# Layer 0 as a pipeline of four-head slots, with scores in row groups and the softmax quotient between mask and clip

### What does this kernel compute?

```python
q = (query @ Wq + bq).reshape(B, Qlen, H, hd).transpose(0, 2, 1, 3)
k = (key_in @ Wk + bk).reshape(B, Klen, H, hd).transpose(0, 2, 1, 3)
v = (key_in @ Wv + bv).reshape(B, Klen, H, hd).transpose(0, 2, 1, 3)
scores = jnp.einsum('bhqd,bhkd->bhqk', q, k) / jnp.sqrt(jnp.float32(hd))
scores = ALPHA * (scores * mask) + (1.0 - ALPHA) * scores
scores = jnp.clip(scores, -SCORES_CLAMP, SCORES_CLAMP)
attn = jax.nn.softmax(scores, axis=-1)
context = jnp.einsum('bhqk,bhkd->bqhd', attn, v).reshape(B, Qlen, D)
resid = query + context @ Wo + bo
mu = jnp.mean(resid, axis=-1, keepdims=True)
var = jnp.mean(jnp.square(resid - mu), axis=-1, keepdims=True)
return (resid - mu) * jax.lax.rsqrt(var + LN_EPS) * gamma + beta
```

### Which lines change?

The rows of layer 0 are cut in 64 slots of four heads (or of 128 output tokens), and in each turn of one loop every engine works on slots at fixed distances: the scores of slot t-1, the query of slot t, the projection of slot t-7 and the weighing of slot t-2 on TensorE. Queries are no longer split and keys no longer padded: the four heads of a slot are four plain float32 matmuls, each over its own 32 rows of the array, into four banks. VectorE masks four heads in one instruction, divides the slot two before, and clips the four heads in another; ScalarE takes their exponential in one. The layer norm's subtraction and scaling, and all high parts of the input, are made on ScalarE. The keys' stage writes one array of keys in place of two. The bank that takes queries, values, sums and projections is one each, where two alternated before.

```diff
-                    w.wait_ge(k0_low, b - 1)
-                    e.tensor_tensor(k0f[:], ps[:, 2, 0:KT * KV_TILE].rearrange("p (m t) -> p m t", m=KT),
-                                    bk[:].unsqueeze(2).broadcast_to([P, KT, KV_TILE]), ALU.add).then_inc(k0_biased.sem, 1)
-                    w.wait_ge(k0_high, b)
-                    w.wait_ge(k0l_stored, b - 1)
-                    e.tensor_tensor(k0s[1][:], k0f[:], k0s[0][:].bitcast(F32), ALU.subtract).then_inc(k0_low.sem, 1)
+                    w.wait_ge(k0_stored, b - 1)
+                    e.tensor_tensor(k0s[:], ps[:, 2, 0:KT * KV_TILE].rearrange("p (m t) -> p m t", m=KT),
+                                    bk[:].unsqueeze(2).broadcast_to([P, KT, KV_TILE]), ALU.add).then_inc(k0_ready.sem, 1)
...
+    SLOTS = rows * KT
+    MASK, WEIGH, DIVIDE, PROJECT, SUM, NORM, SQUARE = 1, 2, 3, 7, 8, 12, 13
+    END = SLOTS + SQUARE + 3
+    QR, PR, XR, RR, YR = 2, 2, 4, 6, 4
...
+        qt = sb("qt", [P, QR, S])
+        kt = sb("kt", [P, 2, KT, C])
+        v = sb("v", [C, 2, D])
+        m_in, mf = sb("m_in", [C, S]), sb("mf", [C, 2, S])
+        pt = sb("pt", [C, PR, HPT, S])
+        rd, nr, cn = sb("rd", [P, S]), sb("nr", [P, S]), sb("cn", [P, S])
+        cs = [sb(f"c{h}", [P, 2, KT, S], F32R) for h in "hl"]
...
+            def score(i):
+                b, m = divmod(i, KT)
+                w.wait_ge(keys_loaded[b % 2], b // 2)
+                w.wait_ge(q_ready, i)
+                w.wait_ge(masked, i - 1)
+                for j in range(HPT):
+                    part = slice(j * HD0, (j + 1) * HD0)
+                    done = e.matmul(ps[0:C, j, :], kt[part, b % 2, m, :], qt[part, i % QR, :], start=True, stop=True)
+                done.then_inc(scored.sem, 1)
+
+            def query(i):
+                b, m = divmod(i, KT)
+                for k in range(KT):
+                    w.wait_ge(wq_low, k)
+                    w.wait_ge(x_low, b * KT + k)
+                    w.wait_ge(q_ready, i - 1)
+                    done = mm3(e, ps[:, QUERY, :], [w_[:, k, m * P:(m + 1) * P] for w_ in wq], [x_[:, b % 2, k, :] for x_ in xs], k == 0, k == KT - 1)
+                done.then_inc(q_summed.sem, 1)
+
+            def weigh(i):
+                b, m = divmod(i, KT)
+                w.wait_ge(values_loaded[b % 2], b // 2)
+                w.wait_ge(ones_set)
+                w.wait_ge(exped, i)
+                w.wait_ge(divided, i - 1)
+                for j in range(HPT):
+                    h = HPT * m + j
+                    e.matmul(ps[j * HD0:(j + 1) * HD0, VALUE, :], v[:, b % 2, h * HD0:(h + 1) * HD0], pt[:, i % PR, j, :], start=True, stop=True)
+                for j in range(HPT):
+                    done = e.matmul(ps[j * HD0:(j + 1) * HD0, TOTAL, :], ones[:], pt[:, i % PR, j, :], start=True, stop=True)
+                done.then_inc(weighed.sem, 1)
+
+            def project(i):
+                b, q = divmod(i, TQ)
+                w.wait_ge(summed, i - 1)
+                for k in range(KT):
+                    w.wait_ge(wo_low, k)
+                    w.wait_ge(c_low, b * KT + k)
+                    done = mm3(e, ps[:, OUT, :], [c_[:, b % 2, k, q * P:(q + 1) * P] for c_ in cs], [w_[:, k, :] for w_ in wo], k == 0, k == KT - 1)
+                done.then_inc(projected.sem, 1)
+
+            for t in range(END):
+                if 0 <= t - MASK < SLOTS:
+                    score(t - MASK)
+                if t < SLOTS:
+                    query(t)
+                if 0 <= t - PROJECT < SLOTS:
+                    project(t - PROJECT)
+                if 0 <= t - WEIGH < SLOTS:
+                    weigh(t - WEIGH)
...
+            def guess(i):
+                w.wait_ge(weighed, i)
+                w.wait_ge(inverse, i - 1)
+                e.activation(rd[:], ps[:, TOTAL, :], ACT.Ln).then_inc(logged.sem, 1)
+                w.wait_ge(logged, i)
+                e.activation(rd[:], rd[:], ACT.Exp, scale=-1.0).then_inc(guessed.sem, 1)
...
+            def normalise(i):
+                b, q = divmod(i, TQ)
+                w.wait_ge(shift_ready, b)
+                w.wait_ge(wo_low, KT - 1)
+                w.wait_ge(y_stored[i % YR], i // YR - 1)
+                w.wait_ge(squared, i - YR)
+                e.activation(y[:, i % YR, :], res[:, i % RR, :], ACT.Identity, bias=shift[:, q:q + 1], scale=rstd[:, q:q + 1]).then_inc(normed.sem, 1)
...
+                if 0 <= t - DIVIDE < SLOTS:
+                    guess(t - DIVIDE)
+                if 0 <= t - SQUARE < SLOTS:
+                    square(t - SQUARE)
...
+                if 0 <= t - NORM < SLOTS:
+                    normalise(t - NORM)
+                if 0 <= t - DIVIDE < SLOTS:
+                    b, m = divmod(t - DIVIDE, KT)
+                    w.wait_ge(divided, t - DIVIDE)
+                    w.wait_ge(projected, last(b - 2))
+                    e.activation(cs[0][:, b % 2, m, :], cn[:], ACT.Copy).then_inc(c_high.sem, 1)
+                if 0 <= t - MASK < SLOTS:
+                    i = t - MASK
+                    w.wait_ge(clipped, i)
+                    e.activation(pt[:, i % PR, :, :], pt[:, i % PR, :, :], ACT.Exp).then_inc(exped.sem, 1)
...
+            def add_rest(i):
+                q = i % TQ
+                w.wait_ge(projected, i)
+                w.wait_ge(x_biased, i)
+                w.wait_ge(wq_low, KT - 1)
+                w.wait_ge(normed, i - RR)
+                e.tensor_tensor(res[:, i % RR, :], ps[:, OUT, :], xb[:, i % XR, :], ALU.add).then_inc(summed.sem, 1)
+                w.wait_ge(summed, i)
+                e.bn_stats(st[:, q, :], res[:, i % RR, :]).then_inc(stats.sem, 1)
+                w.wait_ge(stats, i)
+                w.wait_ge(shift_ready, i // TQ - 1)
+                e.memset(spare[:, q:q + 1], 0.0)
+                e.bn_aggr(mv[:, q, :], st[:, q, :]).then_inc(means.sem, 1)
+
+            def divide(i):
+                w.wait_ge(guessed, i)
+                w.wait_ge(divided, i - 1)
+                e.tensor_tensor(nr[:], ps[:, TOTAL, :], rd[:], ALU.mult).then_inc(corrected.sem, 1)
+                w.wait_ge(corrected, i)
+                e.scalar_tensor_tensor(out=nr[:], in0=nr[:], scalar=2.0, in1=rd[:], op0=ALU.subtract, op1=ALU.mult).then_inc(inverse.sem, 1)
+                w.wait_ge(inverse, i)
+                w.wait_ge(c_low, i - 1)
+                e.scalar_tensor_tensor(out=cn[:], in0=ps[:, VALUE, :], scalar=-1.0, in1=nr[:], op0=ALU.mult, op1=ALU.mult).then_inc(divided.sem, 1)
...
+            for t in range(END):
+                if t < KT:
+                    split_weight("wo", t, wo, wo_loaded, wo_high, wo_low, 1.0)
+                if 0 <= t - MASK < SLOTS:
+                    i = t - MASK
+                    w.wait_ge(scored, i)
+                    w.wait_ge(factor, i // KT)
+                    w.wait_ge(weighed, i - PR)
+                    e.tensor_tensor(pt[:, i % PR, :, :], ps[0:C, 0:HPT, :], mf[:, i // KT % 2, :].unsqueeze(1).broadcast_to([C, HPT, S]), ALU.mult).then_inc(masked.sem, 1)
+                if 0 <= t - NORM < SLOTS and (t - NORM) % TQ == 0:
+                    b = (t - NORM) // TQ
+                    refine(b, var, rstd, tmp, rstd_guess, rstd_step)
+                    w.wait_ge(rstd_step, b)
+                    e.scalar_tensor_tensor(out=shift[:], in0=mv[:, :, 0], scalar=-1.0, in1=rstd[:], op0=ALU.mult, op1=ALU.mult).then_inc(shift_ready.sem, 1)
+                if 0 <= t - DIVIDE < SLOTS:
+                    divide(t - DIVIDE)
+                if 0 <= t - MASK < SLOTS:
+                    i = t - MASK
+                    w.wait_ge(masked, i)
+                    e.tensor_scalar(pt[:, i % PR, :, :], pt[:, i % PR, :, :], CLAMP, -CLAMP, ALU.min, ALU.max).then_inc(clipped.sem, 1)
+                    if i % KT == 2 and i // KT + 1 < rows:
+                        mask_factor(i // KT + 1)
+                if 0 <= t - SUM < SLOTS:
+                    add_rest(t - SUM)
...
```

More of the change, by code:

```diff
@@ L118, in keys_values @@
         x_s = [sb(f"x_{h}", [P, KT, KV_TILE], F32R) for h in "hl"]
-        k0f = sb("k0f", [P, KT, KV_TILE])
-        k0s = [sb(f"k0{h}", [P, KT, KV_TILE], F32R) for h in "hl"]
-        k1s = sb("k1s", [P, KT, KV_TILE])
+        k0s, k1s = sb("k0s", [P, KT, KV_TILE]), sb("k1s", [P, KT, KV_TILE])
         v_s = [sb(f"v{l}", [KV_TILE, D]) for l in range(2)]
@@ L134, in keys_values @@
         v_ready = [s.one(f"v{l}_ready") for l in range(2)]
-        k0_biased, k0_high, k0_low, k1_ready = s.one("k0_biased"), s.one("k0_high"), s.one("k0_low"), s.one("k1_ready")
-        k0h_stored, k0l_stored, k1_stored = s.dma("k0h_stored"), s.dma("k0l_stored"), s.dma("k1_stored")
+        k0_ready, k1_ready = s.one("k0_ready"), s.one("k1_ready")
+        k0_stored, k1_stored = s.dma("k0_stored"), s.dma("k1_stored")
         v_stored = [s.dma(f"v{l}_stored") for l in range(2)]
@@ L267, in layer0 @@
         x_in = sb("x_in", [P, KT, S])
[L268 to L280, removed]
```

(180 more changed lines are left out.)

276 lines of the change are left out of this document (28 added, 248 removed).

### What does the profiler show before the change?

One profiled execution on the slowest core, in us unless ns is written; L12 is line 12 of the kernel. 1 busy time (PEld: TensorE's weight loads), 2 busy tenths in 40 slices (PEclk: granted clock), 3 DMA queues, 4 the chain that ended last, 5 costly groups with the idle time before them and its releaser, 6 DMA issues. The chain is left out here.

```text
span 3693.9 us, 46369 instructions
## 1 busy us (share of the span) xinstructions
PE 3309.2 (90%) x16840; PEld 2366.8 (64%) x16840; DVE 2620.1 (71%) x4743; ACT 1302.3 (35%) x2274; POOL 1327.7 (36%) x1168
## 2 busy tenths in 40 slices
PE   8799898888459999999999999999999959989998
PEld 7655555555246766677666776677666637767776
DVE  2289999999556866677666766677667648787874
ACT  2245444444232322232222222222223225555553
POOL 0045555665323543344333533344334501111111
PEclk9899999999779999999999999999999979999999
DMA  4522222222222231222212221222222132222221
GB/s 134 145 67 69 71 83 79 70 83 72 87 74 68 67 92 61 67 72 79 75 61 75 66 84 61 75 63 88 67 63 79 58 120 72 104 78 79 86 76 38
DMA packets 173365, 286.89 MB, mean 78 GB/s; under 512 B 79681, under 2 KB 79937, under 8 KB 166481
## 3 DMA queue, kind: packets, MB, share of 16 engines
q1 hardware_dynamic: 167584, 283.11, 24.1%
q10 hardware_dynamic: 5552, 0.82, 0.1%
HBM read 219.80 MB, written 64.06 MB: 77 GB/s over the span
## 5 line engine op out<-in xcount | busy, mean ns | idle before, releaser
L91 PE MATMUL mb_ps<-mb_yh,mb_wih 128*128 128x512 f32 x1216 | 517.3, 425 | 8.9 <-ACT mb_g L995 3.8
L1057 DVE SCALAR_TENSOR_TENSOR mb_cv<-mb_ps,mb_cw,mb_cv 128x511 f32<-128x511 f32 (+2 forms) x480 | 359.1, 748 | 180.6 <-ACT mb_cv L1010 124.2
L93 PE MATMUL mb_ps<-mb_yh,mb_wil 128*128 128x512 f32 x1216 | 483.5, 398 | 0.0
L92 PE MATMUL mb_ps<-mb_yl,mb_wih 128*128 128x512 f32 x1216 | 481.4, 396 | 0.0
L943 PE MATMUL mb_ps<-mb_wo,mb_u 128*128 128x512 f32 x1024 | 453.3, 596 | 3.2 <-POOL mb_u L1222 3.2
L1210 POOL TENSOR_TENSOR mb_xw<-mb_xp,mb_lm 128x192 f32<-128x192 f32 x256 | 131.6, 514 | 827.2 <-DVE mb_xp L1139 827.2
L943 PEld LDWEIGHTS mb_ps<-mb_wo,mb_u 128*128 128x128 f32 x1024 | 194.1, 191 | 224.1 <-issue 216.6
L1214 POOL TENSOR_TENSOR mb_gm<-mb_lm,mb_g 128x512 f32<-128x512 f32 x256 | 328.9, 1285 | 0.0
L1134 DVE TENSOR_TENSOR_SCAN mb_lm<-mb_de,mb_ps 128x512 f32<-128x512 f32 x256 | 298.2, 1205 | 3.5 <-POOL mb_xw L1210 3.5
L91 PE MATMUL l_ps<-l_woh,l_ch 128*128 128x512 f32 x512 | 225.8, 441 | 68.6 <-DVE l_cl L1696 33.8
L91 PEld LDWEIGHTS mb_ps<-mb_yh,mb_wih 128*128 128x128 f32 x1216 | 230.3, 189 | 73.0 <-DVE mb_cv L1057 11.1
(11 more groups left out here) (222 smaller groups left out, 7003.7 us busy)
## 6 DMA issues: line engine op xcount, KB each, us to landing
mb_de<-scratch_decay SPq DMA_DIRECT2D x128, 512.0 KB, 4.7
mb_pb<-scratch_prefix SPq DMA_DIRECT2D x256, 128.0 KB, 3.1
l_x_in<-in_xT SPq DMA_DIRECT2D x16, 1024.0 KB, 6.3
l_xb<-in_x SPq DMA_DIRECT2D x16, 1024.0 KB, 5.4
scratch_y<-l_y SPq DMA_DIRECT2D x16, 1024.0 KB, 3.9
mb_y<-scratch_y SPq DMA_DIRECT2D x64, 256.0 KB, 4.3
scratch_o<-mb_o SPq DMA_DIRECT2D x64, 256.0 KB, 2.4
l_o_in<-scratch_o SPq DMA_DIRECT2D x16, 1024.0 KB, 5.5
```

Source lines behind the costliest of these rows:

```text
L91: e.matmul(out, w[0], x[0], start=start, stop=False)
L92: e.matmul(out, w[0], x[1], start=False, stop=False)
L93: return e.matmul(out, w[1], x[0], start=False, stop=stop)
L1057: e.scalar_tensor_tensor(out=cv[:, ring, n:S], in0=ps[:, bank, 0:S - n], scalar=cw[:, j, k:k + 1], in1=cv[:, ring, n:S], op0=ALU.mult, op1 ...
```

### How fast was the old version?

| what | value |
| --- | --- |
| median of three runs | 3698.16 us |
| the profiled execution, its span | 3695.75 us, 3693.9 us |
| granted TensorE clock, mean of the span | 0.945 |
| 740 to 830 us, inside layer 0 (90 us): PE, DVE, ACT, POOL busy | 80.05, 83.50, 43.08, 57.05 us |
| same stretch: granted clock, DMA share | 0.96, 0.27 |
| 920 to 1010 us, the end of layer 0 (90 us): PE, DVE busy; granted clock | 44.44, 55.79 us; 0.71 |
| last store of layer 0 issued | 996.8 us |

### What did the forecast say?

VectorE and TensorE were taken to bound layer 0's rows, at 8.6 and 8.8 us per slot, 9.4 with waits. Rows falling from 48.3 to 37.6 us, times 15, gain 160 us: 3535 us, range 3465 to 3615.

### Did it help?

Run time went up by 3.5%.

The kernel became slower: 3826.09 us median of four runs (3823.43 to 3829.82) against 3697.88 us, a ratio of 1.0348 (95% interval 1.033 to 1.0365). The profiled execution's span went from 3693.9 to 3821.6 us, and the last store of layer 0 from 996.8 to 1130.2 us. So layer 0 ends 133 us later, and the stages behind it take 6 us less: all of the loss lies in layer 0.

A forecast was written before the change was run, and what follows sets the result against it.

The forecast's parts named there:

- the allowance for waits: Layer 0 rows: two engines at nearly 9 us per slot wait for each other somewhat, so 9.4 us per slot, 37.6 per row.
- one bank for each product: Layer 0 loop: named as a reason VectorE and TensorE wait for each other somewhat, within the 9.4 us per slot.
- The work itself: Layer 0 rows: VectorE left with 34 to 35 us per row, 8.6 per slot; TensorE about 35, 8.8 per slot.
- The row-group scores: TensorE in layer 0: scores cost about 4 us per row if four run side by side, replacing 11.5 us of matmuls.
- the path that was feared: Layer 0 TensorE: new waits lower the clock, row 62 us, time about 3900 us; chance of slower 0.06.
- Filling and draining: Start and end of layer 0's pipeline: taken as equal before and after the change.
- the other suspect: VectorE's turn, follow-up rival without stated chance: quotient before clip delays the exponential; moving it behind gains 50 to 130 us.
- the range that was given for the change: Whole kernel: 3465 to 3615 us in 8 cases of 10, around 3535 us.

### Why was the prediction wrong?

**The main cause.** The prediction said 3535 us, 160 us faster; the kernel took 3826.09 us, 128 us slower. What makes it slower is the order of VectorE's work around the single bank that takes the projection. In each turn of the loop VectorE's add, which empties that bank, stands behind mask, quotient and clip; the mask needs a score of the same turn, and TensorE makes that only after the projection and the weighing of the turn before. So score, mask, quotient, clip, add, projection and weighing form one ring in which each starts after the one before it, 13.81 us per slot where a quarter of a row took 12.1 us before. TensorE waited 215.8 us for the add in 56 waits, 3.9 us each. With the add alone moved to the head of VectorE's turn the kernel took 3631.29 us, 195 us less, and that wait was 14.1 us. (These 195 us hold what the clock cost as well, see below.) A second bank for the projection, the other way to open the ring, was not tried.

**The step that failed: the allowance for waits.** The prediction took each engine's work per slot, found both VectorE and TensorE near 9 us, and added 0.6 us because they "will wait for each other somewhat". That is a sum by engine, right only if every engine can be supplied ahead of its need. It named "one bank for each product" and did not follow the bank through the program: who empties it, at which place of that engine's order, and what stands ahead of it there. The diff had all of it. Followed by the starts in the trace for one slot (719.05 to 732.64 us), the ring is 1.17 us from score to mask, 2.21 to the quotient, 2.04 to the clip, 1.13 to the add, 0.74 to the projection, 4.44 to the weighing and 1.86 to the next score: 13.59 us, against 9.4 us in the prediction. Over all slots the waits are 13.81 - 8.8 = 5.0 us in place of 0.6.

**The work itself was sized well.** VectorE was put at 8.6 us per slot and TensorE at 8.8. The slots of the changed kernel, and below them those of the kernel with VectorE's add and GpSimd's bias addition both moved to the head of their turns (busy time and count of PE, weight loads, DVE, ACT, POOL; granted clock, DMA share, GB/s):

```profile
181.10:1051.20 870.10, 642.97 (x2933) 372.16 (x2931) 526.09 (x691) 382.81 (x577) 389.10 (x280) 0.85 0.19 59
```

```profile
182.40:810.10 627.70, 554.85 (x2933) 315.81 (x2931) 526.99 (x692) 374.87 (x573) 404.88 (x281) 0.96 0.26 82
```

VectorE is busy 526.09 us of the 870.10, that is 8.35 per slot. With the two moves, where TensorE's clock was at 0.96, TensorE is busy 554.85 / 63 = 8.81 us per slot. The row-group scores were counted at 4 us per row; a slot's eight instructions are busy for 1.10 us, 4.4 per row, though each takes 618 ns. The Trainium skill, page "TensorE: Matmul & The Clock Gate", section "Measured speedup vs the span model", lists 3.07 times for four row tiles of 32; the trace agrees that they overlap, and no run here has the single matmul beside it that would give the ratio.

**The clock: a part, not the whole, and not by the path that was feared.** The prediction's way to the slow side was the lower clock on all matmuls, about 3900 us. In the changed kernel the granted clock over the slots is 0.85, and it is the projection that pays: its matmuls follow an idle time of 3.9 us in the mean and start, most of them, 0.43 us apart at the lower level (1.2 GHz; granted clock 0.50 from 726.93 to 729.49 us), while the query's, ahead of the idle time, start 0.23 us apart at the upper (2.4 GHz; 1.00 from 720.42 to 722.50 us). With the gap ahead of the projection filled by four small matmuls whose product nobody reads, the granted clock was 0.99 over the slots, VectorE still waited 250.0 us for the scores (324.6 without the filling), and the kernel took 3753.3 us. So the clock is worth 73 us, and the ring without it still left the kernel slower than before. The Trainium skill, page "TensorE: Matmul & The Clock Gate", section "Wait — 56ns, not 53.3ns?", states 426.7 ns from start to start for 512 columns at the lower level and 215.7 ns at the upper; the trace agrees with the first (0.43 us), and shows 0.23 us for the second, in matmuls that each have a weight load of their own.

**Filling and draining were not equal.** The first masks of the first and the last row, and the last store of layer 0, give the parts. Before, they lie at 190.3, 915.4 and 996.8 us; in the changed kernel at 181.1, 1010.4 and 1130.2 us. The first and last mask before, the last row's first mask before, and the same in the changed kernel:

```profile
L519 DVE TENSOR_TENSOR l_sc<-l_ps,l_mf x256: 665/677/687, 190.3 to 943.5; 77x512 f32<-77x512 f32 x128
```

```profile
915.36 0.68 DVE L519 TENSOR_TENSOR l_sc<-l_ps,l_mf 77x512 f32<-77x512 f32 x1
```

```profile
1010.35 2.29 DVE L508 TENSOR_TENSOR l_pt<-l_ps,l_mf 77x2048 f32<-77x2048 f32 x1 [6.52 <-PE l_ps L319]
```

So the first mask comes 9 us earlier, the fifteen rows up to the last take 829.3 us in place of 725.1, which is 104 us, and from the last row's first mask to the last store it takes 119.8 us in place of 81.4, which is 38 us. The prediction left filling and draining equal; together they cost 29 us, beside the 104 us of the rows.

**What else could have done it, and did not.** The quotient between mask and clip was the other suspect. With the quotient behind the clip the kernel took 3849.61 us, 24 us more, and in no way faster: the ring goes through both in either order. At its new place the quotient's middle instruction, which reads only SBUF, rose from 743 to 1030 ns in the mean. With the weighing ahead of the projection, so that its 1.86 us fill part of the gap, the kernel took 3715.21 us, 111 us less: the ring has one member fewer, and the projection's matmuls, behind a shorter wait, ran faster (617 to 515 ns for the first of each three, at a granted clock of 0.89 over the slots).

**How far the prediction holds without the ring.** With the add first a second wait of the same kind came up: the add waited 96.8 us, in 17 waits, for GpSimd's output bias, the last thing in GpSimd's turn. With that at the head as well the kernel took 3576.93 us at 9.96 us per slot. This is inside the range that was given for the change, 42 us over its centre; it bears out the sums of the engines' work, for a kernel that has two orders changed, and not the forecast for this one. What stays open is the last 0.56 us per slot; TensorE's weighing there still waits for the quotient, 52.5 us between 200 and 800 us, and it was not tried alone. The last row there takes 98.6 us from its first mask to the last store, still 17 us more than before.

### What carries over to other kernels?

When a pipeline gives each product a single buffer, write down the ring through each buffer before summing engines: producer, the reader, everything ahead of the reader in its engine's order, and what that needs from the producer. The slot can be no shorter than the longest ring, whatever the engines' busy times say; and an instruction that frees a buffer belongs at the head of its engine's turn, with its own inputs made a turn early. In this ring TensorE's waits, 3.9 us in the mean, were paid twice: once as idle time and once more in the matmuls behind them, at the lower clock level.

### What did the runs show of the hardware that was not expected?

VectorE's quotient instruction with both inputs in SBUF takes 0.69 us alone, and moving it by one place in VectorE's order changed its mean by 0.29 us. What decided here is which engine began first. With the quotient behind the clip, 25 of the 61 began while GpSimd's scaling by gamma ran: they took 1.31 to 1.74 us and each ended 0.55 us after the scaling did. In 15 the scaling began during the quotient: these quotients took 0.69 us, and the scaling took 1.55 to 1.76 us where its median is 1.27. The quotient's neighbours that read PSUM stayed at 0.68 and 0.69 us in both orders. The Trainium skill, page "SBUF — State Buffer", section "Who interferes with whom", says that a VectorE instruction with two SBUF inputs contends with a GpSimd instruction that reads SBUF, and the trace agrees where GpSimd's instruction had begun first (1.52 us in the mean against 0.69).

Four float32 matmuls per slot with 32 columns of weights, put into TensorE's gap and with a product that nothing reads, held the granted clock at 1.00 over a stretch (700 to 800 us) in which TensorE otherwise got 0.84 to 0.87, and made the kernel 73 us faster although they add work.
